# Counting the degree of every source: ScalarE's signs in place of VectorE's one-hot rows

## The chip, the cores and the metric

The kernel runs on one core of a Trainium2 chip. The metric is the device time in microseconds (us) of one execution. Engines are TensorE (PE; PEld is its weight load), VectorE (DVE), ScalarE (ACT), GpSimd (POOL) and SyncE (SP), which issues DMAs.

## The reference, cut to what matters

Two rounds of a graph network and an FFN run over 6250 nodes of 256 numbers, with 100,000 edges (src, dst), sorted by dst and random in src. The second graph round needs, for every node, how often it is a source, plus one for its own loop:

```python
deg = segment_sum(ones_like(src), src, num_segments=N)     # src holds the loops too
deg_rsqrt = rsqrt(deg)
vals = deg_rsqrt[src] * deg_rsqrt[dst]
h = x @ W.T
out = segment_sum(vals[:, None] * h[dst], src, num_segments=N)
```

It comes after the first round's FFN, `y = gelu(sel @ w1 + b1) @ w2 + b2`, with the tanh form of GELU, 1024 hidden columns, and a gate per node.

## The kernel before, in words

The engines are programmed by hand, one block of code for each, and meet at semaphores. Stages are separated by `phase_end` (line 308), which drains an engine and waits for the others; SyncE and GpSimd do not stop at all of them. 6250 nodes are padded to 50 tiles of 128, and the FFNs go over 25 pairs of tiles.

**Stages.** The first edge stage (391 blocks of 256 edges) is followed by its output product, by norms and a top-k, by the first FFN (from 1886 to 2262 us of the profile; here the degrees are counted), by the node products of the second graph round (to 2343), by the second edge stage (from 2535), which gathers rows of `h2` with indirect DMAs issued by POOL, and by the second FFN.

**Beside them POOL sorts the edges.** The edge records have to be ordered by source for the second edge stage. Their positions are computed in the first edge stage, and POOL scatters the records into DRAM with one indirect DMA for each of the 800 columns (`scatter_src`, line 575, its DMA at line 576), the first 259 between its gathers and the other 541 one behind another (lines 595 to 606), with a wait for earlier ones at every 20th. The index column (`pos_all`) and the record column (`rec_all`) lie in SBUF. At the end POOL raises `s_order` (line 609). SyncE has stored the node products by then (`store_h`, line 460), waits at line 461 for `s_order` and loads the ends of the record blocks (lines 415 to 417). VectorE makes windows of them (`windows(1)`), and only then, behind the end of the phase, can the second edge stage load records and gather (line 571).

**The first FFN.** `pair_steps` (line 370) writes out three pairs, loops over 22 in turns of two and ends with a last second layer. For pair q:

- TensorE (`ffn`, line 985) counts the degrees of pair q-1, then does the first layer of pair q, eight chunks of two matmuls into four banks in turn (lines 999 to 1005), then the second layer of pair q-1, 16 matmuls (lines 1007 to 1014). A chunk waits until its bank's last GELU, four chunks back, is done.
- ScalarE (`ffn_act`, line 768) does one GELU of 128x256 for each chunk (line 775).
- VectorE (`ffn1`, line 1476) writes the one-hot rows of pair q, then adds the bias (line 1491), the gated sum (line 1496) and the statistics (line 1148) of pair q-1.

**Counting degrees.** The 100,000 sources lie as 125 partitions x 800 columns; each pair takes 32 columns (`DCOL`). `src_hi` is source // 128, the tile, and `src_lo` source % 128, the position in it, both in bf16. For its 32 columns VectorE writes two one-hot arrays with two `tensor_tensor` compares (line 1481): `ohl`, 125 x 32 x 128, 1 where the position is `src_lo`, and `ohh`, 125 x 32 x 50, 1 where the tile is `src_hi`. Both are double buffered by pair, and VectorE waits for `s_ctrd` before it writes a buffer again. TensorE (`count_degrees`, line 986) multiplies each column's `ohl` (as weights) by its `ohh`; bank 5 sums up over all 800 columns to a table of position by tile, that is the degree of each node. After the last pair VectorE adds 1 and takes the reciprocal (lines 1504 and 1505), and ScalarE takes the root (line 798).

Sign is used before on ScalarE at line 680, in the first stage, with a bias from `rs` chosen by the loop's counter.

Of the kernel before, what the change touches and what calls it, by code (L numbers as in the profile page):

```python
# [26 lines left out]
BF16 = mybir.dt.bfloat16  # L27
I32 = mybir.dt.int32
U32 = mybir.dt.uint32
ALU = mybir.AluOpType  # L30
ACT = mybir.ActivationFunctionType
AX = mybir.AxisListType

P = 128
# [11 lines left out]
TILES = 50  # L46
NPAD = TILES * P
PAIRS = TILES // 2
ROWS, COLS = 125, 800
# [9 lines left out]
def wait(eng, sem, value):  # L59

    if isinstance(value, int) and value <= 0:
        return
    eng.wait_ge(sem, value)
# [26 lines left out]
def gnn_ffn_kernel(nc, x, src, dst, edge_attr, edge_weight, aw_W, aw_b, m1_W, m1_b, m2_W, m2_b,  # L90
# [14 lines left out]
    FCH = w1.shape[1] // P  # L105
# [4 lines left out]
    DCOL = COLS // PAIRS  # L110
# [15 lines left out]
    with ctx:  # L126
# [10 lines left out]
        W = sb("W", [P, 7168])  # L137


        def col(at, dt=F32, n=COLS):  # L140
            v = R[0:ROWS, at:at + n]
            return v if dt is F32 else v.bitcast(dt)

        dst_i, src_i, nxt_i = col(0, I32), col(800, I32), col(1600, I32)
# [10 lines left out]
        mask2 = [col(4400 + k * HEAD, n=HEAD) for k in range(2)]  # L155
        mask2_i = [col(4400 + k * HEAD, I32, n=HEAD) for k in range(2)]
        scan2 = [col(5200 + k * HEAD, n=HEAD) for k in range(2)]
        src_lo, src_hi = col(11392, BF16, COLS // 2), col(11792, BF16, COLS // 2)

        w1_sb = R[:, 0:2048].rearrange("p (k n) -> p k n", k=2)  # L160
        w2_sb = R[:, 2048:4096].rearrange("p (c n) -> p c n", n=H)
# [21 lines left out]
        s50 = W[:, 5420:5420 + 8 * TILES].rearrange("p (k t) -> p k t", k=8)  # L183
        Mq = W[:, 5824:5824 + NQ]
        dcast, vcast = W[:, 6272:6400], W[:, 6400:6528]
        node_i = W[:, 6528:6528 + TILES].bitcast(I32)

        ends = W[0:1, 4096:4096 + 2 * NT].bitcast(I32).rearrange("p (k t) -> p k t", k=2)
# [4 lines left out]
        ohl = [W[:, k:k + DCOL * P // 2].bitcast(BF16).rearrange("p (c n) -> p c n", n=P) for k in (0, 3584)]  # L193
        ohh = [W[:, k + DCOL * P // 2:k + DCOL * (P + TILES) // 2].bitcast(BF16).rearrange("p (c n) -> p c n", n=TILES)
               for k in (0, 3584)]
# [16 lines left out]
        iota_f = sb("iota_f", [P, 512])  # L212
        iota_b = sb("iota_b", [P, P], BF16)
        pidx_i = sb("pidx_i", [P, 1], I32)
        pidx = sb("pidx", [P, 1])
# [92 lines left out]
        def phase_end(eng, k):  # L308

            if k in (2, 3, 4):  # L310
                eng.drain().then_inc(s_middle, 1)
                eng.wait_ge(s_middle, 4 * (k - 1))
            else:
                n = k + 1 if k < 2 else k - 2
                eng.drain().then_inc(s_phase, 1)  # L315
                eng.wait_ge(s_phase, 5 * n)
# [53 lines left out]
        def pair_steps(eng, step):  # L370

            for q in range(3):
                step(q, q % 2, ("L1", "L2") if q else ("L1",))
            with eng.Fori(0, (PAIRS - 3) // 2) as u:
                for j in range(2):
                    step(u * 2 + 3 + j, (1 + j) % 2, ("L1", "L2"))
            step(PAIRS, PAIRS % 2, ("L2",))
# [258 lines left out]
        def _(eng):  # L636
# [128 lines left out]
            eng.wait_ge(s_w2, 80)  # L765
            phase_end(eng, 3)

            def ffn_act(f, func, batches=False):
                def step(q, b):
                    for c in range(FCH):  # L770
                        m = FCH * q + c
                        eng.wait_ge(f["L1"], m + 1)
                        if c == 0:
                            wait(eng, f["L2"], q - 1)
                        eng.activation(Hb[:, b, c, :], bank[c % 4][:, 0:256], func,  # L775
                                       bias=bcol[:, 8 + c:9 + c]).then_inc(f["act"], 1)
                if batches:

                    for q in range(LAG):
                        step(q, q % 2)  # L780
                    with eng.Fori(0, BATCHES - 1) as i:
                        for j in range(BATCH):
                            step(i * BATCH + (LAG + j), (1 + j) % 2)
                            if j == 0:
                                root(i + 5, bass.ds(i * (2 * BATCH), 2 * BATCH))
                    root(BATCHES + 4, slice(2 * (PAIRS - LAG), 2 * (PAIRS - 1)))
                    root(BATCHES + 5, slice(2 * (PAIRS - 1), TILES))
                    return
                for q in range(3):
                    step(q, q % 2)  # L790
                with eng.Fori(0, (PAIRS - 3) // 2) as u:
                    for j in range(2):
                        step(u * 2 + 3 + j, (1 + j) % 2)

            ffn_act(f1, ACT.Gelu_apprx_tanh)
            phase_end(eng, 4)
            eng.wait_ge(s_deg, 1)
            eng.activation(rs[:, :], rs_t[:, :], ACT.Sqrt).then_inc(s_deg, 1)
# [35 lines left out]
        def _(eng):  # L834
# [150 lines left out]
            def ffn(f, degrees=False):  # L985
                def count_degrees(q, b, first=False, last=False):

                    eng.wait_ge(s_ohl, q + 1)
                    for c in range(DCOL):
                        ins = eng.matmul(bank[5][:, 0:TILES], ohl[b][0:ROWS, c, :], ohh[b][0:ROWS, c, :],  # L990
                                         start=(first and c == 0), stop=(last and c == DCOL - 1))
                    ins.then_inc(s_ctrd, 1)

                def step(q, b, do):
                    if degrees and "L2" in do:
                        peeled = isinstance(q, int)
                        count_degrees(q - 1, 1 - b, peeled and q == 1, peeled and q == PAIRS)
                    if "L1" in do:
                        for c in range(FCH):
                            m = FCH * q + c  # L1000
                            wait(eng, f["act"], m - 3)
                            for k in range(2):
                                ins = eng.matmul(bank[c % 4][:, 0:256], w1_sb[:, k, c * P:(c + 1) * P],  # L1003
                                                 XT[:, k, bass.ds(q * 256, 256)], start=(k == 0), stop=(k == 1))
                            ins.then_inc(f["L1"], 1)
                    if "L2" in do:
                        r, d = q - 1, 1 - b
                        eng.wait_ge(f["act"], r * FCH + FCH)
                        wait(eng, f["y"], r - 1)
                        for g in range(2):  # L1010
                            for c in range(FCH):
                                ins = eng.matmul(bank[6 + d][:, g * H:(g + 1) * H], Hb[:, d, c, g * P:(g + 1) * P],  # L1012
                                                 w2_sb[:, c, :], start=(c == 0), stop=(c == FCH - 1))
                        ins.then_inc(f["L2"], 1)
                pair_steps(eng, step)

            ffn(f1, degrees=True)
            phase_end(eng, 4)
            schedule(2)
            node_products(p2)  # L1020
# [34 lines left out]
        def _(eng):  # L1055
# [30 lines left out]
            chain(eng.tensor_scalar(nxt_i, src_i, 7, None, ALU.logical_shift_right))  # L1086
            chain(eng.tensor_copy(src_hi, nxt_i))
            chain(eng.tensor_scalar(nxt_i, src_i, P - 1, None, ALU.bitwise_and))
            chain(eng.tensor_copy(src_lo, nxt_i))
            eng.wait_ge(s_cos, 1)  # L1090
            chain(eng.tensor_scalar(recf[:, :, 2], tmpc, 0.5, 0.5, ALU.mult, ALU.add))
            eng.sem_inc(s_recs, 1)
# [383 lines left out]
            def ffn1(q, b, do):  # L1476
                if "L1" in do:

                    wait(eng, s_ctrd, q - 1)
                    for oh, key, n in ((ohl[b], src_lo, P), (ohh[b], src_hi, TILES)):  # L1480
                        ins = eng.tensor_tensor(oh[0:ROWS, :, :],
                                                iota_b[0:ROWS, 0:n].unsqueeze(1).to_broadcast([ROWS, DCOL, n]),
                                                key[:, bass.ds(q * DCOL, DCOL)].unsqueeze(2)
                                                .to_broadcast([ROWS, DCOL, n]), ALU.is_equal)
                    ins.then_inc(s_ohl, 1)
                if "L2" in do:
                    r, c = q - 1, 1 - b
                    eng.wait_ge(f1["L2"], r + 1)
                    wait(eng, s_x1, r * 2)
                    t3 = tmp.rearrange("p (g n) -> p g n", g=2)  # L1490
                    eng.tensor_tensor(t3, bank[6 + c][:, :].rearrange("p (g n) -> p g n", g=2),
                                      rowC[:, :].unsqueeze(1).to_broadcast([P, 2, H]), ALU.add).then_inc(f1["y"], 1)
                    eng.wait_ge(f1["y"], r + 1)
                    for g in range(2):
                        v = tile_of_x(r * 2 + g)
                        eng.scalar_tensor_tensor(v, tmp[:, g * H:(g + 1) * H], gate[:, bass.ds(r * 2 + g, 1)], v,
                                                 ALU.mult, ALU.add).then_inc(s_x1, 1)
                    for g in range(2):
                        eng.wait_ge(s_x1, r * 2 + g + 1)
                        measure(r * 2 + g, tile_of_x(r * 2 + g), s_stat)  # L1500

            pair_steps(eng, ffn1)
            eng.wait_ge(s_ctrd, PAIRS)
            chain(eng.tensor_scalar(rs_t[:, :], bank[5][:, 0:TILES], 1.0, None, ALU.add))
            chain(eng.reciprocal(rs_t[:, :], rs_t[:, :]))
            phase_end(eng, 4)
            eng.sem_inc(s_deg, 1)
# [185 lines left out]
```

## Time and profile before

| | |
|---|---|
| median of 3 runs | 3994.51 us (3994.24 to 3994.6) |
| the profiled execution: its own time | 3997.2 us |
| its span, first to last instruction | 3995.2 us |
| mean granted TensorE clock | 0.941 of full |
| busy over the span | PE 3284.4, DVE 2614.7, ACT 1357.3, POOL 2516.7 us |
| first FFN, with the counting | 1886 to 2262 us |
| last scatter of POOL | 2517.3 us |

The profile gives one execution. A timeline row starts with the start and the length in us; a group of instructions gives its busy time, the mean of one in ns and the idle time before it with what ended that. Registers, branches and semaphores are not counted as busy. Spans on POOL are rough; the distance from start to start is firm.

### The profile page before, as it was taken

To read this page: it belongs to the slowest core of one execution; us is meant where nothing else is said; L and a number is where in the kernel's file an instruction comes from. 1 tells how busy PE (TensorE), PEld (TensorE's weight loads), DVE (VectorE), ACT (ScalarE), POOL (GpSimd) and SP (SyncE) were. 2 spreads that over 40 slices of the span, in tenths; PEclk is the share of its full clock that TensorE was granted. 3 is DMA by queue.
4 is the path that set the end of the run, shared out by engine and by line. 5 is a ranking of instruction groups with operands and counts; after the bars stand their busy time and mean duration, and the time that the engine had idled before them with its cause. 6 is when DMAs were issued, how large, how long until landed. Compare 5 with 4: busy or idle time off the path is not lost. (4 is left out here: it accounts for less than half of the span.)

```text
span 3995.2 us, 76067 instructions
## 1 busy us (share of the span) xinstructions
PE 3284.4 (82%) x18552; PEld 2794.0 (70%) x18552; DVE 2614.7 (65%) x6627; ACT 1357.3 (34%) x2865; POOL 2516.7 (63%) x2437
## 2 busy tenths in 40 slices
PE   2699999999999999884999840477777777757997
PEld 1499999999999999872888630355555555536886
DVE  7789988888888777687555530466666666662344
ACT  2466666666666666544222220000000000012332
POOL 1055567777777777577888877677777777750000
PEclk9899999999999999995999875799999999988999
DMA  4133333333333333210000010233333333310000
GB/s 120 57 84 84 84 83 84 82 85 83 86 84 84 88 86 84 68 26 1 2 1 1 20 51 1 65 104 104 104 104 104 104 105 104 105 38 24 19 18 27
DMA packets 329241, 265.44 MB, mean 66 GB/s; under 512 B 247988, under 2 KB 277745, under 8 KB 329061
## 3 DMA queue, kind: packets, MB, share of 16 engines
q0 software_dynamic: 100816, 207.58, 18.2%
q1 hardware_dynamic: 222974, 52.96, 6.4%
q10 hardware_dynamic: 5396, 4.32, 0.4%
q8 instruction: 17, 0.28, 0.0%
q14 instruction: 38, 0.31, 0.0%
HBM read 242.08 MB, written 21.99 MB: 66 GB/s over the span
## 5 line engine op out<-in xcount | busy, mean ns | idle before, releaser
L571 POOL DMA_INDIRECT W<-h,erec x1564 | 1538.5, 984 | 766.6 <-issue 364.2
L1035 PE MATMUL bank<-W 128*128 128x256 f32 x3128 | 779.3, 392 | 225.1 <-DMA W<-h,erec 222.6
L1035 PEld LDWEIGHTS bank<-W 128*128 128x128 f32 x3128 | 564.2, 190 | 441.0 <-issue 359.9
L576 POOL DMA_INDIRECT rec_s<-R x541 | 660.7, 1221 | 165.0 <-issue 165.0
L912 PE MATMUL bank<-m_sb,W 128*128 128x256 f32 x3128 | 739.0, 379 | 0.0
L912 PEld LDWEIGHTS bank<-m_sb,W 128*128 128x128 f32 x3128 | 594.2, 190 | 77.3
L1546 DVE SCALAR_TENSOR_TENSOR X<-bank,rs,X 128x256 f32 x782 | 342.5, 479 | 369.3 <-PE bank L1035 368.1
L923 PEld LDWEIGHTS bank<-W 128*128 128x128 f32 x3128 | 410.5, 191 | 21.6 <-DVE W L1321 1.5
L660 ACT ACTIVATE st<-st (+3 forms) x11 | 2.4, 222 | 1241.4 <-DVEq L1168 1241.3
L1293 DVE SCALAR_TENSOR_TENSOR W<-W,bank 128x512 f32<-128x512 f32 x391 | 266.9, 682 | 236.5 <-ACT W L707 230.8
L899 PE MATMUL bank<-W,m1e 101*128 101x128 f32 x3128 | 415.9, 276 | 0.0
L704 ACT ACTIVATE W<-bank 128x512 f32<-128x512 f32 x391 | 233.7, 598 | 526.0 <-PE bank L912 515.3
L923 PE MATMUL bank<-W 128*128 128x64 f32 x3128 | 391.4, 268 | 1.3 <-DVE W L1321 1.3
L899 PEld LDWEIGHTS bank<-W,m1e 101*128 101x128 f32 x3128 | 382.6, 193 | 0.6 <-issue 0.4
L1003 PE MATMUL bank<-XT,R 128*128 (+1 forms) x1600 | 360.4, 384 | 14.5 <-DVEq L315 11.7
L1012 PE MATMUL bank<-R 128*128 128x256 f32 x1600 | 353.4, 379 | 0.0
L1003 PEld LDWEIGHTS bank<-XT,R 128*128 128x128 f32 x1600 | 305.4, 192 | 56.1 <-DVEq L315 11.8
L775 ACT ACTIVATE R<-bank,bcol 128x256 f32<-128x256 f32 x400 | 189.1, 474 | 456.4 <-PE bank L1003 456.4
L1012 PEld LDWEIGHTS bank<-R 128*128 128x128 f32 x1600 | 303.9, 190 | 41.3
L576 POOL DMA_INDIRECT rec_s<-srec,sidx x259 | 263.0, 1015 | 92.5 <-issue 73.2
L1321 DVE SCALAR_TENSOR_TENSOR W<-W 128x512 f32<-128x512 f32 x391 | 266.4, 681 | 0.2
L1308 DVE SCALAR_TENSOR_TENSOR W<-W,bank 128x512 f32<-128x512 f32 x391 | 265.9, 680 | 0.0
(273 smaller groups left out, 3804.0 us busy)
## 6 DMA issues: line engine op xcount, KB each, us to landing
W<-h,erec POOLq DMA_INDIRECT x1564
attr<-in_edge_attr SPq DMA_DIRECT2D x390, 50.0 KB
h<-W SPq DMA_DIRECT2D x100, 128.0 KB, 1.7
rec_s<-R POOLq DMA_INDIRECT x541, 2.1
erec<-rec_d SPq DMA_DIRECT2D x391, 3.0 KB, 1.9
erec<-rec_s SPq DMA_DIRECT2D x391, 3.0 KB, 1.7
X<-in_x SPq DMA_DIRECT2D x1, 6144.0 KB
out_x<-W SPq DMA_DIRECT2D x24, 256.0 KB, 2.1
```

Source lines behind the costliest of these rows:

```text
L571: eng.indirect_dma_start(out=Gt[:, a % GSET, g, :], out_offset=None, in_=table[:, :], in_offset=where).then_inc(s_out[a % GSET], 16)
L576: eng.indirect_dma_start(out=rec_s[:, :], out_offset=bass.IndirectOffsetOnAxis(ap=place, axis=0), in_=record, in_offset=None).then_inc(s_d ...
L899: ins = eng.matmul(bank[2 + b][:, h * 256 + g * P:h * 256 + (g + 1) * P], m1e[:, g, h * P:(h + 1) * P], attrT[0:GRP * GI + 1, b, :], start ...
L912: ins = eng.matmul(bank[4 + b][:, g * H:(g + 1) * H], S1[:, b, k, g * P:(g + 1) * P], m2_sb[:, k, :], start=False, stop=(k == 1 and g == G ...
L923: ins = eng.matmul(bank[6 + b][:, h * P:h * P + width], Mb[:, b, g, h * P:(h + 1) * P], Ob[:, b, g, 0:width], start=(g == 0), stop=(g == G ...
L1003: ins = eng.matmul(bank[c % 4][:, 0:256], w1_sb[:, k, c * P:(c + 1) * P], XT[:, k, bass.ds(q * 256, 256)], start=(k == 0), stop=(k == 1))
L1012: ins = eng.matmul(bank[6 + d][:, g * H:(g + 1) * H], Hb[:, d, c, g * P:(g + 1) * P], w2_sb[:, c, :], start=(c == 0), stop=(c == FCH - 1))
L1035: ins = eng.matmul(bank[b][:, j * H:(j + 1) * H], hot, Gt[:, a % GSET, g, :], start=(g == 0), stop=(g == GRP - 1))
L1293: eng.scalar_tensor_tensor(S1[:, b0, :, :].rearrange("p k n -> p (k n)"), Eb1[:, b0, :], LN_TOP, bank[2 + b0][:, :], ALU.min, ALU.max).the ...
L1308: eng.scalar_tensor_tensor(Eb2[:, b1_, :], Eb2[:, b1_, :], LN_TOP, bank[4 + b1_][:, :], ALU.min, ALU.max).then_inc(e1["max2"], 1)
L1321: eng.scalar_tensor_tensor(Mb[:, b1_, :, :].rearrange("p g n -> p (g n)"), Eb2[:, b1_, :], -LOG2, Gt[:, a1 % GSET, :, :].rearrange("p g n ...
L1546: eng.scalar_tensor_tensor(v, bank[b][:, j * H:(j + 1) * H], rs[:, bass.ds(r + j, 1)], v, ALU.mult, ALU.add).then_inc(e2["add"], 1)
```

## The change: what it does

`ohl` no longer holds one-hot rows but signs, written by ScalarE, one Sign step for each of the pair's 32 columns, four ahead of each GELU. For a source at position p of its tile the step gives sign(j + 0.5 - p) for j = 0 to 127: -1 below p, +1 from p on. VectorE still writes `ohh`. TensorE multiplies and sums as before, so column t of bank 5 holds at row j the sources of tile t at or below j, less those above. Half the difference of rows j and j-1 is the count at j; at row 0 it is half the sum of that row and the tile's total, which `tot[:, 1, :]` has. VectorE builds the difference matrix (`step_d`) after its last pair, copies bank 5 to SBUF, TensorE multiplies once more (50 columns), and VectorE adds the rest. `src_lo` becomes 0.5 - position in f32, as the bias, so it takes 800 columns, and `src_hi` moves behind it. On TensorE the counting goes behind the first layer and waits for the last GELU of its pair as well.

```diff
-        src_lo, src_hi = col(11392, BF16, COLS // 2), col(11792, BF16, COLS // 2)
+        src_lo, src_hi = col(11392), col(12192, BF16, COLS // 2)
+        signed, step_d, step_t = W[:, 6740:6740 + TILES], W[:, 6912:7040], W[:, 7040:7168]
...
-            def ffn_act(f, func, batches=False):
+            def ffn_act(f, func, batches=False, signs=False):
                 def step(q, b):
+                    if signs:
+                        wait(eng, s_ctrd, q - 1)
                     for c in range(FCH):
+                        for k in range(c * DCOL // FCH, (c + 1) * DCOL // FCH) if signs else ():
+                            eng.activation(ohl[b][0:ROWS, k, :], iota_f[0:ROWS, 0:P], ACT.Sign,
+                                           bias=src_lo[:, bass.ds(q * DCOL + k, 1)])
                         m = FCH * q + c
                         eng.wait_ge(f["L1"], m + 1)
...
-            ffn_act(f1, ACT.Gelu_apprx_tanh)
+            ffn_act(f1, ACT.Gelu_apprx_tanh, signs=True)
...
                     eng.wait_ge(s_ohl, q + 1)
+                    eng.wait_ge(f["act"], q * FCH + FCH)
                     for c in range(DCOL):
...
                 def step(q, b, do):
-                    if degrees and "L2" in do:
-                        peeled = isinstance(q, int)
-                        count_degrees(q - 1, 1 - b, peeled and q == 1, peeled and q == PAIRS)
                     if "L1" in do:
...
                             ins.then_inc(f["L1"], 1)
+                    if degrees and "L2" in do:
+                        peeled = isinstance(q, int)
+                        count_degrees(q - 1, 1 - b, peeled and q == 1, peeled and q == PAIRS)
                     if "L2" in do:
...
             ffn(f1, degrees=True)
+            eng.wait_ge(s_ohl, PAIRS + 1)
+            eng.matmul(bank[5][:, 64:64 + TILES], step_d, signed, start=True, stop=True).then_inc(s_ctrd, 1)
...
-            chain(eng.tensor_copy(src_lo, nxt_i))
+            chain(eng.tensor_scalar(src_lo, nxt_i, -1.0, 0.5, ALU.mult, ALU.add))
...
-                    for oh, key, n in ((ohl[b], src_lo, P), (ohh[b], src_hi, TILES)):
-                        ins = eng.tensor_tensor(oh[0:ROWS, :, :],
-                                                iota_b[0:ROWS, 0:n].unsqueeze(1).to_broadcast([ROWS, DCOL, n]),
-                                                key[:, bass.ds(q * DCOL, DCOL)].unsqueeze(2)
-                                                .to_broadcast([ROWS, DCOL, n]), ALU.is_equal)
-                    ins.then_inc(s_ohl, 1)
+                    eng.tensor_tensor(ohh[b][0:ROWS, :, :],
+                                      iota_b[0:ROWS, 0:TILES].unsqueeze(1).to_broadcast([ROWS, DCOL, TILES]),
+                                      src_hi[:, bass.ds(q * DCOL, DCOL)].unsqueeze(2)
+                                      .to_broadcast([ROWS, DCOL, TILES]), ALU.is_equal).then_inc(s_ohl, 1)
...
+            chain(eng.tensor_scalar(step_t, iota_f[:, 0:P], -1.0, None, ALU.add))
+            chain(eng.tensor_scalar(step_t, step_t, pidx[:, 0:1], 0.5, ALU.is_equal, ALU.mult))
+            chain(eng.scalar_tensor_tensor(step_d, ident[:, :], 0.5, step_t, ALU.mult, ALU.subtract))
+            chain(eng.tensor_scalar(c1[:, 1:2], pidx[:, 0:1], 0.0, 0.5, ALU.is_equal, ALU.mult))
+            chain(eng.tensor_scalar(rs_t[:, :], tot[:, 1, :], c1[:, 1:2], 1.0, ALU.mult, ALU.add))
             eng.wait_ge(s_ctrd, PAIRS)
-            chain(eng.tensor_scalar(rs_t[:, :], bank[5][:, 0:TILES], 1.0, None, ALU.add))
+            chain(eng.tensor_copy(signed, bank[5][:, 0:TILES]))
+            eng.sem_inc(s_ohl, 1)
+            eng.wait_ge(s_ctrd, PAIRS + 1)
+            chain(eng.tensor_tensor(rs_t[:, :], bank[5][:, 64:64 + TILES], rs_t[:, :], ALU.add))
```

## Rows read from the trace of the kernel before

**Rows 1.** Busy us by stage: length, PE, PEld, DVE, ACT, POOL, clock, DMA share, GB/s.

```profile
1886.00:2262.00 376.00, 371.25 (x2400) 326.41 (x2400) 209.46 (x179) 97.13 (x202) 316.52 (x196) 0.99 0.02 1
...
2343.00:2518.00 175.00, 0.00 (x0) 0.00 (x0) 0.00 (x0) 0.00 (x0) 133.21 (x138) 0.51 0.03 2
```

**Rows 2.** Waits of SyncE, 1500 to 2600 us: total, times, longest.

```profile
SPq L461 <- POOLq L609: 176.7, 1, 176.7
```

**Rows 3.** Timeline, last scatter to first gather.

```profile
2517.34 0.97 POOL L576 DMA_INDIRECT rec_s<-R  x1 [0.30 <-issue]
...
2535.13 0.98 POOL L571 DMA_INDIRECT W<-h,erec  x1 [16.82 <-DMA erec<-rec_s]
```

**Rows 4.** Instruction groups, the FFN stage and the 158 us behind it: POOL's scatters.

```profile
L576 POOL DMA_INDIRECT rec_s<-R x196 | 317.4, 1620 | 59.8 <-issue 59.8
...
L576 POOL DMA_INDIRECT rec_s<-R x124 | 120.7, 973 | 37.8 <-issue 37.8
```

**Rows 5.** Timeline of POOL in the FFN stage.

```profile
1955.73 0.97 POOL L576 DMA_INDIRECT rec_s<-R  x1 [0.30 <-issue]
1957.01 0.97 POOL L576 DMA_INDIRECT rec_s<-R  x1 [0.30 <-issue]
1958.28 5.16 POOL L576 DMA_INDIRECT rec_s<-R  x1 [0.30 <-issue]
1963.74 1.43 POOL L576 DMA_INDIRECT rec_s<-R  x1 [0.30 <-issue]
...
1971.85 1.17 POOL L576 DMA_INDIRECT rec_s<-R  x1 [0.31 <-issue]
```

**Rows 6.** Timeline of VectorE over the same time.

```profile
1955.71 0.69 DVE L1491 TENSOR_TENSOR W<-bank,rowC 128x512 f32<-128x512 f32 x1 [6.24 <-PE bank L1012]
...
1958.17 6.16 DVE L1481 TENSOR_TENSOR W<-iota_b,R 125x4096 bf16<-125x4096 bf16 x2
1970.43 0.69 DVE L1491 TENSOR_TENSOR W<-bank,rowC 128x512 f32<-128x512 f32 x1 [6.11 <-PE bank L1012]
1971.30 0.88 DVE L1496 SCALAR_TENSOR_TENSOR X<-W,gate,X 128x256 f32 x2 [0.17 <-DVE W L1491]
```

**Rows 7.** Groups by shape, FFN stage: the one-hot writes.

```profile
L1481 DVE TENSOR_TENSOR W<-iota_b,R 125x4096 bf16<-125x4096 bf16 x25 | 110.4, 4416 | 0.4 <-SPq L311 0.2
...
L1481 DVE TENSOR_TENSOR W<-iota_b,R 125x1600 bf16<-125x1600 bf16 x25 | 45.5, 1818 | 0.0
```

**Rows 8.** Groups by shape, ScalarE, whole span.

```profile
L698 ACT ACTIVATE W<-bank 128x512 f32<-128x512 f32 x391 | 234.0, 598 | 19.4 <-PE bank L899 2.8
...
L680 ACT ACTIVATE R<-R,rs 125x800 f32<-125x800 bf16 x50 | 47.7, 955 | 1.5 <-ACT R L680 0.2
...
L669 ACT ACTIVATE XT<-bank 128x256 f32 x44 | 15.5, 383 | 8.0 <-PE bank L862 7.5
...
L775 ACT ACT_TABLE_LOAD x7 | 9.0, 1283 | 89.0 <-PE bank L1003 64.2 <-PE bank L1012 24.8
```

**Rows 9.** ScalarE steps back to back, and line 756's register steps.

```profile
1704.40 0.84 ACT L732 ACTIVATE W<-bank,bcol 128x256 f32<-128x256 f32 x2 [1.36 <-PE bank L952]
...
1814.44 0.60 ACT L756 ACTIVATE W<-X,st 128x256 f32 x1 [0.27 <-DVE X L1423]
1814.95 0.36 ACT L761 ACTIVATE XT<-bank 128x256 f32 x1
...
L756 ACTq FUSED_REGOPS  x88: 46/73/94, 1794.2 to 1837.0; - x88
```

**Rows 10.** Timeline of all engines, one first layer and its GELUs.

```profile
1956.24 7.15 PE L1003 MATMUL bank<-XT,R 128*128 x32
...
1957.46 0.47 ACT L775 ACTIVATE R<-bank,bcol 128x256 f32<-128x256 f32 x1 [8.28 <-PE bank L1003]
...
1959.11 0.47 ACT L775 ACTIVATE R<-bank,bcol 128x256 f32<-128x256 f32 x1 [0.39 <-PE bank L1003]
```

**Rows 11.** Line 1088 at the start: ns least/median/most.

```profile
L1088 DVE TENSOR_SCALAR R<-R x1: 578/578/578, 35.1 to 35.1; 125x800 int32<-125x800 int32 x1
```

## The prediction

> **What bounds the kernel now.** I began with the stage that the change touches, the first FFN, and asked who is last when it and the next stage end. The table by stage [rows 1] shows TensorE busy for 371.25 of 376 us in the FFN stage, with its clock granted in full (0.99): inside the stage TensorE is the bound. From 2343 to 2518, behind the node products, it does nothing for 175 us while POOL alone works. The SyncE waits say the same in one line [rows 2]: line 461, which loads the record ends once all records are scattered, waits 176.7 us for POOL's line 609, having stored the last node tile before. The timeline there [rows 3] has POOL's last scatter at 2517.34 and the first gather of the second edge stage at 2535.13. So the path through this stretch is POOL's stream of scatters (line 576), and the FFN lies beside it with 176.7 us to spare. What makes the FFN longer costs nothing up to there; what makes the scatters shorter moves everything after 2517 forward.
>
> POOL's own rows [rows 4] show what to look at: 196 scatters in the FFN stage take 317.4 us, 1620 ns each; the 124 after it 120.7 us, 973 ns each, and undelayed ones start 1.28 us apart (1955.73, 1957.01) [rows 5]. At 972 ns the 196 would take 190.5 us, so 126.9 us of the stage is delay, 5.08 us for each of the 25 pairs.
>
> The two engines' timelines side by side [rows 5, 6] name the cause. VectorE runs the two one-hot writes of line 1481 from 1958.17 for 6.16 us; the scatter begun at 1958.28 takes 5.16 us instead of 0.97 and the next 1.43. The delay ends with each of the two writes: the first, 4.42 us long [rows 7], ends at 1962.59 and the scatter 0.85 later; the second ends at 1964.33 and the scatter 0.84 later. So a scatter needs something about 0.12 us after it starts, and waits for VectorE to release it. The small case fits too: the two steps of line 1496 (both operands in SBUF) end at 1972.18, the scatter begun at 1971.85 takes 1.17. Line 1491, which reads PSUM, delays nothing: it runs at 1955.71, the scatter of 1955.73 takes 0.97.
>
> The Trainium skill (SBUF — State Buffer, Who interferes with whom) speaks both ways. A VectorE instruction with two SBUF inputs contends with a GpSimd instruction that reads SBUF, but it infers that `tensor_tensor` does not stall descriptor generation. By the first the change helps POOL; by the second it would do nothing there. The trace shows `tensor_tensor` holding an indirect DMA issue, 5.16 against 0.97 us.
>
> **The change, part by part.**
>
> *Removed: VectorE's write of 125x4096*, 25 times 4.42 us [rows 7]. VectorE is not the bound; the worth lies in POOL. *Kept: the write of 125x1600*, 1.82 us. Alone it holds a scatter for 1.82 less the time until the next scatter needs its access, which is anything from 0 to 1.28: so 0.54 to 1.82 us per pair. I take the middle, 1.18, since the trace has no such write alone. (A share by length of the present 5.0 would give 1.45, inside these bounds.) Line 1496's delays, of the kind of the 1.17 us scatter [rows 5], 0.2 us in each of 14 pairs and so 2.8 us, I leave. Delay after: 25 x 1.18 + 2.8 = 32.3 us. **Gain on POOL's path: 126.9 - 32.3 = 94.6 us**; bounds 25 x 0.54 and 25 x 1.82 give 110.6 and 78.6. The number of scatters, the wait on every 20th and the later stages stay; the last scatter moves from 2517 to about 2423. What is late next is the FFN's path, with 176.7 - 94.6 = 82.1 us left if nothing else changed.
>
> *Added: 32 Sign steps per pair on ScalarE*, 125x128 each, with a bias from SBUF at an address from the loop's register. No row has one, so both bounds: Sign at 125x800 with such a bias takes 955 ns, and 512 against 256 columns cost 598 - 383 = 215 ns more, 0.84 each [rows 8]; so 955 - 672 x 0.84 = 391 ns. A successor starts early: two steps of line 732, shaped and fed like the 0.47 us GELUs [rows 10], take 0.84, so they are 0.37 apart, 0.10 less than their length [rows 9]. That gives 0.29 per sign (floor: line 669, 256 columns from PSUM without a bias operand, brought to 128, 383 - 107 = 276 ns, less 100: 0.18). The ceiling is no overlap plus an address computation of its own for each, 73 ns as those of line 756: 0.46. I take 0.29, as after line 756's step of 1814.44, 0.60 long and with addresses from a register, the next starts at 1814.95, 0.51 later.
>
> Four signs and a GELU are then 4 x 0.29 + 0.37 = 1.53 us, eight times 12.2 us, within the pair's 14.72 (line 1491 at 1955.71 and 1970.43) [rows 6]. But they are not spread evenly. TensorE's first layer takes 0.86 us a chunk (a GELU of 0.47 and 0.39 idle before it [rows 10]) over four banks, and a GELU begins 0.36 after its chunk's end (first matmul 1956.24, first GELU 1957.46). The eighth chunk needs the fourth GELU, which ends at 0.86 + 0.36 + 0.37 + 3 x 1.53 = 6.2 us against a need at 7 x 0.86 = 6.0. With the crossing some 0.3 us per pair: 8 us, and 5 for the first two pairs, where signs stand before the first GELUs. At 0.46 a chunk is 2.21, the pair 17.7 and ScalarE the bound: 25 x 2.96 + 5 = 79 us. With the tail's 3, below, that is 16 us, or 82 at the ceiling, where the two paths would end together.
>
> *Moved: the counting matmuls* go behind the first layer and wait for the last GELU of their pair as well, which guards the signs. Behind them queues the second layer, which needs the same GELU, so the wait adds nothing. The 32 matmuls keep their shape and so their cost. *Added on ScalarE is a wait* for the counts of the pair before last, ahead of the signs and so of the pair's GELUs: TensorE ends those counts right after the first layer of the last pair, while ScalarE is still four chunks of 1.53 us behind. It costs nothing while that holds.
>
> *Tail of the stage:* six more VectorE steps of at most 128 columns, each under the 0.58 us of line 1088's 800 [rows 11], one 50-column matmul and two crossings like the 0.36 above: at most 5 us, I take 3. They lie on the FFN's path, covered by the rest of the 82 us; without cover they cost just that. *At the start* a cast of 800 columns becomes an arithmetic step; line 1088 beside it, such a step, takes 0.58 us in all, so the difference lies within half a us either way. I take 0.
>
> **Sum.** The profiled execution took 3997.2 us for a span of 3995.2: 3997.2 - 94.6 = 3902.6. The median of the runs, 3994.5, is 2.7 lower, so **3900 us**. (By what the Trainium skill's SBUF page infers for `tensor_tensor`, it would be 3994.5.)
>
> **The rivals.**
>
> *The FFN's path becomes last.* For: ScalarE goes from 97 of 376 us busy [rows 1] to over 0.8 of the stage, and any slower sign lands on TensorE. Against: even 0.46 stays inside. At 0.50 per sign a pair is 18.96 us, the path grows by 25 x 4.24 + 8 = 114, and the gain is 176.7 - 114 = 63: 3932. Chance 0.10.
>
> *No effect on POOL.* The removed write is not what holds the scatters, or the remaining one holds them as long; the FFN's growth is covered: 3994. Against: each delay ends with its write [rows 5, 6]. Chance 0.04. What the Trainium skill infers for `tensor_tensor`, above, would come out this way.
>
> *Slower: table loads.* If Sign isn't served by the table that GELU has loaded, each of the 200 chunks gets two loads of 1.283 us [rows 8]. A chunk is then 1.53 + 2.57 = 4.1, the pair 32.8 us, the path 25 x 18.1 + 8 = 460 longer, 176.7 of it covered: 3994.5 + 283 = 4278. It decides from 6.9 us per pair on, (176.7 - 3) / 25, so from some seven loads a pair, (6.9 + 2.5) / 1.283, with 14.72 - 12.2 = 2.5 free on ScalarE; by its pace alone, from 0.58 us a sign. For: no row has Sign beside GELU. Against: Sign ran between Copy steps, and line 680 has no load [rows 8]. Chance 0.03. The Trainium skill (ScalarE: Activation LUTs, Table sets: the hidden batching unit) says that cheap functions appear in every set, though its list there doesn't name sign.
>
> *A larger gain* than the bounds, 0.03: the kept write slips between scatters.
>
> **How the numbers follow.** My forecast has 0.80. Its bounds are 3884 to 3916, and line 1496's 2.8 us may go or double: 3881 to 3919. A little of the first rival belongs in: 3880 to 3925. Faster by over 0.2% (8 us, about what a measurement can tell): forecast, first rival and larger gain, 0.93; within it 0.04; slower 0.03.
>
> **What would show it.** In the FFN stage scatters of mean near 1.1 us; POOL's last scatter near 2423; SyncE's line 461 waiting 60 to 75 us; 800 ScalarE steps near 390 ns, 0.29 apart, one table load in the stage; the pair 14.9 to 15.2 us. Wrong if line 461 hardly waits (first rival), if scatters stay near 1.6 us (second), or if loads repeat at line 775 (third).

## The result, and the profile after

| | before | after |
|---|---|---|
| median of the runs beside each other | 3994.38 us | 3887.64 us |
| profiled execution: span | 3995.2 us | 3885.9 us |
| ScalarE busy | 1357.3 us | 1569.3 us |
| VectorE busy | 2614.7 us | 2506.2 us |
| last scatter of POOL | 2517.34 us | 2412.28 us |
| first gather behind it | 2535.13 us | 2430.03 us |

The ratio is 0.9736, with a 95% interval of 0.9719 to 0.9752: 107 us faster, with 3900 forecast and 3880 to 3925 as its range. Lines have moved; 576 is now 577, 461 is 462, 775 is 781 (the signs are 775), 1481 is 1489, 1491 is 1498 and 1496 is 1503; the kernels with added matmuls have the last three at 1492, 1501 and 1506.

The waits of SyncE, as in [rows 2], 1500 to 2600 us: POOL is still last, and the FFN's path now has 60.4 us to spare where it had 176.7.

```profile
SPq L462 <- POOLq L610: 60.4, 1, 60.4
```

The groups of the FFN stage and what directly follows, 1886 to 2290 us, by shape: the scatters as in [rows 4], the new signs, the GELUs and the write that is left as in [rows 7].

```profile
L577 POOL DMA_INDIRECT rec_s<-R x299 | 313.5, 1049 | 91.1 <-issue 91.1
L775 ACT ACTIVATE W<-iota_f,R 125x128 bf16<-125x128 f32 x800 | 255.3, 400 | 46.9 <-SPq L312 46.9
...
L781 ACT ACTIVATE R<-bank,bcol 128x256 f32<-128x256 f32 x200 | 93.5, 468 | 60.5 <-PE bank L1007 60.5
L1489 DVE TENSOR_TENSOR W<-iota_b,R 125x1600 bf16<-125x1600 bf16 x25 | 45.3, 1815 | 0.4 <-SPq L312 0.2
...
L781 ACT ACT_TABLE_LOAD x1 | 1.3, 1283 | 0.0
```

An undelayed scatter takes 0.969 us in this execution, so 299 of them 289.7, and 23.8 us of the stage are delay, 0.95 per pair, where there were 126.9. The other gain lies there and nowhere else: from the last scatter (105.1 us earlier) to the first gather (105.1 earlier) nothing has changed. 103.1 of the 105.1 are the delay; some 2 are the scatters' own pace, 1.273 us from start to start here (nine from 1966.49 to 1977.95) and 1.276 in the trace of before; among the runs below, kernels with the very same scatters show now the one and now the other. The profiled spans differ by 4.2 more, in the second edge stage: its gathers take 994.2 us in the trace of before and 989.9 here, and from 985 to 993 in the traces below, where that stage's code is the same. The medians do not show this difference.

POOL's timeline, as in [rows 5], and VectorE's, as in [rows 6], over two pairs:

```profile
1962.86 0.96 POOL L577 DMA_INDIRECT rec_s<-R  x1 [0.30 <-issue]
1964.13 2.05 POOL L577 DMA_INDIRECT rec_s<-R  x1 [0.30 <-issue]
1966.49 0.96 POOL L577 DMA_INDIRECT rec_s<-R  x1 [0.30 <-issue]
...
1979.23 1.77 POOL L577 DMA_INDIRECT rec_s<-R  x1 [0.30 <-issue]
```

```profile
1961.07 0.69 DVE L1498 TENSOR_TENSOR W<-bank,rowC 128x512 f32<-128x512 f32 x1 [10.81 <-PE bank L1019]
...
1963.51 1.83 DVE L1489 TENSOR_TENSOR W<-iota_b,R 125x1600 bf16<-125x1600 bf16 x1
1976.02 0.69 DVE L1498 TENSOR_TENSOR W<-bank,rowC 128x512 f32<-128x512 f32 x1 [10.68 <-PE bank L1019]
...
1978.34 1.81 DVE L1489 TENSOR_TENSOR W<-iota_b,R 125x1600 bf16<-125x1600 bf16 x1
```

One scatter per pair is held until the write ends and takes 0.84 us from there: 1963.51 + 1.83 = 1965.34, and the scatter ends at 1966.18; 1978.34 + 1.81 = 1980.15, and the scatter ends at 1981.00. The pair is 14.95 us long.

ScalarE's timeline in a pair, 1961 to 1969 us:

```profile
1961.84 0.47 ACT L781 ACTIVATE R<-bank,bcol 128x256 f32<-128x256 f32 x1 [2.63 <-PE bank L1007]
1962.21 1.26 ACT L775 ACTIVATE W<-iota_f,R 125x128 bf16<-125x128 f32 x4
1963.38 0.45 ACT L781 ACTIVATE R<-bank,bcol 128x256 f32<-128x256 f32 x1
1963.73 1.27 ACT L775 ACTIVATE W<-iota_f,R 125x128 bf16<-125x128 f32 x4
```

Four signs take 1.17 us from the first to the GELU behind them, 0.29 each, and a chunk 1.52 (1963.38 to 1964.90 is the same again). Each sign inside the loop does have an address computation of its own, and it is hidden: four signs of the first pair, written out without it, take the same 1.17 us (1894.75 to 1895.92).

```profile
L775 ACT ACTIVATE W<-iota_f,R x800: 385/400/438, 1887.2 to 2256.3; 125x128 bf16<-125x128 f32 x160
L775 ACTq FUSED_REGOPS  x704: 46/46/75, 1924.6 to 2252.8; - x176
```

ScalarE idles for 2.63 us in every pair shown and waits for TensorE, so it is not the bound of the stage. The one table load of the stage stands ahead of its first GELU; Sign and the tanh GELU alternate 200 times without another.

### The profile page after: what moved, and what is told of

It reads as the page before. It is cut to its first block and busy times, and to the rows that moved or that the text cites. A ratio compares the mean times of both kernels' runs of the same rounds, so it can differ in the third digit from the quotient of the medians.

```text
span 3885.9 us, 77527 instructions
## 1 busy us (share of the span) xinstructions
PE 3291.4 (85%) x18554; PEld 2791.8 (72%) x18554; DVE 2506.2 (64%) x6608; ACT 1569.3 (40%) x3665; POOL 2400.8 (62%) x2437
## 5 line engine op out<-in xcount | busy, mean ns | idle before, releaser
L572 POOL DMA_INDIRECT W<-h,erec x1564 | 1521.8, 973 | 772.1 <-issue 374.6
L577 POOL DMA_INDIRECT rec_s<-R x541 | 555.8, 1027 | 164.9 <-issue 164.9
L1302 DVE SCALAR_TENSOR_TENSOR W<-W,bank 128x512 f32<-128x512 f32 x391 | 266.6, 682 | 237.6 <-ACT W L708 231.9
L775 ACT ACTIVATE W<-iota_f,R 125x128 bf16<-125x128 f32 x800 | 255.3, 400 | 46.9 <-SPq L312 46.9
```

The source lines that it names most:

```text
L572: eng.indirect_dma_start(out=Gt[:, a % GSET, g, :], out_offset=None, in_=table[:, :], in_offset=where).then_inc(s_out[a % GSET], 16)
L577: eng.indirect_dma_start(out=rec_s[:, :], out_offset=bass.IndirectOffsetOnAxis(ap=place, axis=0), in_=record, in_offset=None).then_inc(s_d ...
L775: eng.activation(ohl[b][0:ROWS, k, :], iota_f[0:ROWS, 0:P], ACT.Sign, bias=src_lo[:, bass.ds(q * DCOL + k, 1)])
L1302: eng.scalar_tensor_tensor(S1[:, b0, :, :].rearrange("p k n -> p (k n)"), Eb1[:, b0, :], LN_TOP, bank[2 + b0][:, :], ALU.min, ALU.max).the ...
```

## The experiments

There are five theories. **Theory 1**: VectorE's write holds POOL's scatters, because both of its inputs lie in SBUF, and this hold is the whole gain; **1a** says that the scatters fall into step with the pair, **1b** that they meet the write at random. **Theory 2**: the write does not hold them. **Theory 3**: it holds them by its length or form. **Theory 4**: every matmul added to the stage costs time. **Theory 5**: it holds them by the type of its input. Each run was compared with the kernel before on the same chip: the removal, both first runs with an input in PSUM and ScalarE's added work with 3992.5 us; the changed kernel again, 16 and 32 more matmuls and the counting moved back with 3995.8; the control for the type, 48 more matmuls with the changed kernel beside them, and the last run with 3991.9.

### Only the removal, without the signs

```diff
-                    for oh, key, n in ((ohl[b], src_lo, P), (ohh[b], src_hi, TILES)):
+                    for oh, key, n in ((ohh[b], src_hi, TILES),):
...
+            for k in range(2):
+                chain(eng.memset(ohl[k][0:ROWS, :, :], 1.0))
             pair_steps(eng, ffn1)
```

> The kernel before, with VectorE's write of 125x4096 left out (both of its buffers are set to 1.0 once ahead of the stage, so the degrees are not the reference's) and no signs on ScalarE. It separates what the removal is worth from what the signs cost. Theory 1, the removed write's hold on POOL is the whole effect and the signs are covered: 3880 to 3900 us, as with the change. Theory 1a, the scatters fall into step with the pair: a hold delays by what is left of the pair's 14.72 us after eleven cycles of 1.276, 0.68 us, so 17 us in all and 3994.4 - 124.3 + 17 = 3887; theory 1b, random phase, 1.18 a pair: 3900. Theory 2, POOL isn't held by this write: 3994.

3881.5 us, ratio 0.9722 (0.9706 to 0.9738), last scatter at 2402.1. The groups of 1880 to 2262 us:

```profile
L576 POOL DMA_INDIRECT rec_s<-R x287 | 296.0, 1031 | 87.5 <-issue 87.5
```

296.0 - 287 x 0.969 = 17.9 us of delay, 0.72 per pair: 1a had 0.68 and 1b 1.18. So the removal by itself brings the gain, and Theory 2 falls. The 10 us between the last scatters of this kernel and of the changed one are 5.9 of hold and the rest mostly an earlier start of the scatters (1687.7 against 1692.9), in a stage that the edit does not touch. The 5.9 are what the signs take back: they lengthen the pair from 14.72 to 14.95 us, and the hold per pair from 0.72 to 0.95. The ratios, 0.9722 and 0.9736, are too close to show it.

### Both writes kept, but with one input in PSUM

```diff
-                                                iota_b[0:ROWS, 0:n].unsqueeze(1).to_broadcast([ROWS, DCOL, n]),
+                                                bank[4][0:ROWS, 0:n].unsqueeze(1).to_broadcast([ROWS, DCOL, n]),
...
+            chain(eng.tensor_copy(bank[4][:, 0:P], iota_f[:, 0:P]))
             pair_steps(eng, ffn1)
```

> The kernel before with both one-hot writes kept, but their node numbers read from a PSUM bank (f32, copied there once) instead of SBUF: one SBUF input in place of two. Theory 1, a second SBUF input is what holds the scatter: no scatter is delayed by line 1481, last scatter near 2393, 3994.4 - 124 = 3870 us, below the changed kernel. Theory 3, what holds is the length or form of the write (bf16, compare, SBUF output): 3994, scatters at 1620 ns as before.

3862.9 us, ratio 0.9674 (0.9657 to 0.969). The groups of 1886 to 2262 us:

```profile
L576 POOL DMA_INDIRECT rec_s<-R x294 | 286.5, 974 | 89.6 <-issue 89.6
...
L1481 DVE TENSOR_TENSOR W<-bank,R 125x4096 bf16<-125x4096 f32 x25 | 110.4, 4415 | 0.3
...
L1481 DVE TENSOR_TENSOR W<-bank,R 125x1600 bf16<-125x1600 f32 x25 | 45.4, 1815 | 0.0
```

The writes take 4415 and 1815 ns, as before, and hold nothing: 294 scatters in the time of 196, 974 ns each. What is left, 286.5 - 294 x 0.968 = 1.9 us, lies with the gated sum (line 1496), both of whose inputs are still in SBUF. Where such writes run, scatters come and go unhurt:

```profile
1958.33 6.16 DVE L1481 TENSOR_TENSOR W<-bank,R 125x4096 bf16<-125x4096 f32 x2
```

```profile
1958.93 0.97 POOL L576 DMA_INDIRECT rec_s<-R  x1 [0.31 <-issue]
1960.21 0.97 POOL L576 DMA_INDIRECT rec_s<-R  x1 [0.30 <-issue]
1961.48 0.96 POOL L576 DMA_INDIRECT rec_s<-R  x1 [0.30 <-issue]
```

The first edit took VectorE's work away; this one leaves all of it and gains more, since it frees the smaller write too. What cost 107 us was not VectorE's time but the place of its inputs. The result is 7 us below the expected 3870: some 2.7 are POOL's faster pace (the last scatter starts 127.7 us earlier, with 125.0 of hold gone), 2 are in the kernel before, which was at 3992.5 on this chip, and 1 is hold that the expectation had left in.

### A control for the type

The PSUM copy is f32 where the SBUF one was bf16. Here the node numbers are read as f32 from SBUF (`iota_f` for `iota_b`).

> The kernel before with the node numbers of both one-hot writes read as f32 from SBUF, as the PSUM version reads f32: a control for the type. Theory 1, the second SBUF input holds the scatter: 3993 us, scatters at 1620 ns. Theory 5, in the PSUM version it was the type: 3863.

3992.3 us, ratio 1.0001 (0.9992 to 1.0011). The groups of 1886 to 2262 us:

```profile
L576 POOL DMA_INDIRECT rec_s<-R x196 | 316.9, 1617 | 59.7 <-issue 59.7
```

The same as before, so the place of the input decides and not its type. Theory 5 falls here, as Theory 3 did with the run above.

### The changed kernel with its last write reading PSUM

The same edit in the changed kernel, for line 1489.

> The changed kernel, its remaining write of 125x1600 reading the node numbers from PSUM. Theory 1: its hold of 0.96 us a pair goes, 3887.6 - 24 = 3864 us, last scatter near 2389, and SyncE waits some 36 us for POOL. Theory 3: 3888.

3864.2 us, ratio 0.9674 (0.9658 to 0.969); last scatter at 2388.6, SyncE's wait 38.9 us. The hold of 23.8 us was all that was left to gain there. Signs or no signs, the scatters then run at their own pace.

### More work for ScalarE

```diff
+                        if signs:
+                            eng.wait_ge(s_cos, 2 * m + (TILES + 1))
+                            for v in (m2_sb.rearrange("p k n -> p (k n)"), attr.rearrange("p a n -> p (a n)")[:, 0:512]):
+                                eng.activation(v, iota_f[:, :], ACT.Copy).then_inc(s_cos, 1)
                         eng.wait_ge(f["L1"], m + 1)
```

> The changed kernel with two more copies of 128x512 on ScalarE ahead of each GELU of the first FFN. It asks what is last once ScalarE is slower. By the slack of 60.4 us: a chunk is 4 x 0.293 + 0.36 + 2 x 0.53 = 2.59 us, the pair 20.7, the FFN's path 25 x 5.8 = 145 us longer, 85 more than the slack: 3972 us (3960 to 3985), and SyncE hardly waits for POOL. If the FFN's path is not next, or the slack is not what the wait says: 3888.

3968.4 us, ratio 0.9942 (0.9925 to 0.9959). The pair is 20.53 us, and SyncE no longer waits for POOL: its stores of node products (SPq L404) run until 2496, POOL's last scatter starts at 2423.7. The slack read from one wait told the time within 4 us of the expected 3972. This is also what the first rival would have looked like.

### Does the hold follow the pair's length?

After each pair's hold, the scatters start again from the end of VectorE's write, and the next write comes a fixed pair later. If whole cycles of 1.273 us lie between (the expectations have 1.2715), the hold is the remainder, the same every time or in turns, and no average over phases. The next three kernels add 16, 32 and 48 counting matmuls per pair that nobody reads, on TensorE, which is not on the path (the 48 go round the same 32 columns):

```diff
                     eng.wait_ge(f["act"], q * FCH + FCH)
+                    for c in range(16):
+                        eng.matmul(bank[4][:, 0:TILES], ohl[b][0:ROWS, c, :], ohh[b][0:ROWS, c, :],
+                                   start=True, stop=True)
                     for c in range(DCOL):
```

> The changed kernel again, beside the next three on the same chip: 3885 to 3890 us.

> The changed kernel with 16 more counting matmuls per pair, into a bank nobody reads: TensorE's pair grows from 14.95 to 15.45 us, 12.5 us over the stage, all within the 60 us that the FFN has to spare. Theory 1a, scatters in step with the pair: the write's hold is the pair less eleven cycles of 1.2715 us, 15.45 - 13.99 = 1.46 in place of 0.96, so the time grows by 12 us, to 3900. Theory 1b, random phase: no change, 3888.

> The same with 32 more matmuls: the pair is 15.94 us, 25 us over the stage, still covered. Theory 1a: twelve cycles now fit, the hold is 15.94 - 15.26 = 0.68, so the time falls by 7 us, to 3881, although there is more work. Theory 1b: 3888.

The changed kernel measured 3888.5 us (ratio 0.9733, 0.972 to 0.9747), with 16 more 3898.9 (0.9759, 0.9746 to 0.9773), with 32 more 3906.0 (0.9774, 0.9761 to 0.9788). The second met 1a; the third was expected to fall to 3881 and rose. Sixteen matmuls cost 0.41 us and not 0.50, so its pair is 15.77 us and not 15.94: twelve cycles of this trace's 1.276 leave 0.46, and the write can't hold a scatter for so little (1.82 - 1.28 = 0.54 at least). It stays at eleven, with 1.7 us of hold, of which the gated sum (line 1506 here) makes 0.11 to 0.22: its first step starts at 2121.57 and takes 0.48, and the scatter of 2121.71 ends at 2122.90, 0.85 after it. POOL's timeline with 32 more:

```profile
2106.04 1.08 POOL L577 DMA_INDIRECT rec_s<-R  x1 [0.31 <-issue]
2107.43 2.48 POOL L577 DMA_INDIRECT rec_s<-R  x1 [0.30 <-issue]
...
2121.71 1.19 POOL L577 DMA_INDIRECT rec_s<-R  x1 [0.31 <-issue]
2123.20 2.60 POOL L577 DMA_INDIRECT rec_s<-R  x1 [0.30 <-issue]
```

That made a sharper test: 48 more have to bring the time down again, against Theory 4.

> The changed kernel again, beside the next three on the same chip: 3885 to 3890 us.

> The changed kernel with 48 more counting matmuls per pair, where 32 gave 3906 us and 16 gave 3899. An extra 16 has cost 0.41 us, so the pair is 16.18 us. Theory 1a, in step: 11 cycles would leave 2.1 us of hold, more than write and gated sum hold together on any pair so far, 12 leave 16.18 - 12 x 1.273 = 0.90; the time falls again to 3888, with SyncE waiting some 30 us. Theory 4, every matmul added costs time: 3913 or more. Theory 1b, random phase: 3893.

3882.8 us, ratio 0.9724 (0.9711 to 0.9737), beside 3886.2 (0.9729, 0.9716 to 0.9742) for the changed kernel: the two ratios can't be told apart, and the expected 3888 was 5 us too high, 2 of them in the changed kernel on this chip. More work than the kernel at 3906 (0.9774), and 20 us or so less time, so Theory 4 falls; the FFN's path grows all the while (SyncE's wait is down to 28.5 us). POOL's groups over the whole stage, which ends later with each kernel (from 1886 to 2290, 2295 and 2305 us), in the order 16, 32, 48; that of the changed kernel stands above:

```profile
L577 POOL DMA_INDIRECT rec_s<-R x292 | 316.3, 1083 | 89.0 <-issue 89.0
```

```profile
L577 POOL DMA_INDIRECT rec_s<-R x291 | 322.2, 1107 | 88.8 <-issue 88.8
```

```profile
L577 POOL DMA_INDIRECT rec_s<-R x312 | 325.0, 1042 | 95.1 <-issue 95.1
```

With the undelayed length of each trace (0.969, 0.972 and 0.969 us) taken off as above:

| kernel | pair, us | cycle, us | whole cycles | left over | hold measured, per pair |
|---|---|---|---|---|---|
| removal alone | 14.72 | 1.273 | 11 | 0.72 | 0.72 |
| changed | 14.95 | 1.273 | 11 | 0.95 | 0.95 |
| 16 more | 15.36 | 1.274 | 11 | 1.35 | 1.33 |
| 32 more | 15.77 | 1.276 | 11 | 1.73 | 1.57 |
| 48 more | 16.18 | 1.274 | 12 | 0.89 | 0.91 |

The 32 row's mean holds the first pairs, which are not in step yet; its timeline has 0.11 + 1.51 and 0.22 + 1.63. Theory 1b gives 1.18 for all five and falls. The kernel with more work for ScalarE fits too: its pair of 20.53 us less 15 cycles of 1.273 is 1.43, and its holds are 1.57 in one pair and 0.19 + 1.11 in the next.

The kernel before was in step as well, over two pairs. The pair behind that of [rows 5, 6]:

```profile
1973.33 6.42 POOL L576 DMA_INDIRECT rec_s<-R  x1 [0.30 <-issue]
```

```profile
1972.76 6.14 DVE L1481 TENSOR_TENSOR W<-iota_b,R 125x4096 bf16<-125x4096 bf16 x2
```

Here one scatter is held through both writes, to 0.85 us behind the second. With 0.97 each taken off, the four held scatters of the two pairs (5.16, 1.43, 1.17 and 6.42 us) have 10.3 us of hold; two pairs of 14.72 less 15 cycles of 1.276 leave 10.3.

### The counting back ahead of the first layer

`count_degrees` is called before the first layer again, as it was, with its new wait kept.

> The changed kernel with the counting matmuls back ahead of the first layer, with their wait for the last GELU kept. The last GELU of the pair before ends some 2.5 us before they start, so nothing waits: 3888, pair still 14.95 us. Rival, the move was needed: the pair and the stage grow, covered up to 60 us, seen in the stage and not in the time.

3891.8 us, ratio 0.9733 (0.972 to 0.9747), the pair 14.95 us, hold the same (299 scatters, 1048 ns). The move is worth nothing that these runs can tell.

### The version that beats both

> The kernel before with the one-hot writes reading PSUM, again, beside the changed kernel: 3863 us, 25 below the changed one.

Beside the changed kernel at 3886.2 (0.9716 to 0.9742), the kernel before with the PSUM operand ran in 3861.4 us, ratio 0.9672 (0.9659 to 0.9685). One copy and one changed operand make it 25 us faster than the changed kernel, without ScalarE's 800 signs, the second matrix and the longer tail.

## Why the prediction was right, point by point

- **The path.** Reading SyncE's wait for POOL first made the rest follow: TensorE is 99% busy inside the stage, and yet the time is POOL's. One sentence went too far, "What makes the FFN longer costs nothing up to there": with 58 to 60 us still to spare, 16 and 32 more matmuls cost 10 and 17 us, since the pair's length sets the hold. In the change itself that is 5.9 us, for the 0.23 us by which the signs lengthen the pair.
- **The hold.** 126.9 us of delay were there, and the removed write made most of it: shown by taking the write away and by moving its operand. "The delay ends with each of the two writes" is true of the pair that was read; in the next, one scatter is held through both.
- **The hold of the kept write** is the term that was mis-sized. The prediction took "the middle, 1.18, since the trace has no such write alone". It was 0.95, and line 1503 gave almost nothing where 2.8 us were left for it: 23.8 against 32.3 us. The middle of 0.54 to 1.82 supposes random meetings, and they are in step. The trace had what was needed: a pair of 14.7 to 15.0 us less eleven cycles of 1.276 leaves 0.7 to 1.0. Of the miss, 107 against 94.6, this is 8.5 us; the rest is 2 us of POOL's pace and what runs differ by.
- **The signs.** 0.29 us apart as forecast, from Sign at 800 columns less the columns, less the overlap; length 400 ns for 391; a chunk 1.52 for 1.53; the pair 14.95 within 14.9 to 15.2. The address computations, which the ceiling had charged at 73 ns, take 46 and run beside the signs.
- **The slack.** 82.1 - 16 = 66 us were forecast for SyncE's wait, 60.4 came: POOL gained 10 us more, and the FFN's path grew by 176.7 - 105.1 - 60.4 = 11 and not 16.
- **The rivals.** Table loads did not come. The Trainium skill (ScalarE: Activation LUTs, Table sets: the hidden batching unit) says that cheap functions are in every set; for Sign, which it does not name there, beside the tanh GELU this trace agrees, one load of 1283 ns in the stage. What the Trainium skill infers of `tensor_tensor` (SBUF — State Buffer, Who interferes with whom), that it leaves descriptor generation alone, does not hold for the issue of an indirect DMA here: 5.16 us against 0.97. The Trainium skill's rule beside it, two SBUF inputs against a GpSimd instruction that reads SBUF, fits all runs here. Which step of the issue is held, the reading of its index column or another, no run shows.

## What to carry to other kernels

Before asking what an instruction costs its own engine, look at what it does to the engine on the path: a VectorE compare with both operands in SBUF stopped POOL's indirect DMAs for as long as it ran, and with one operand in PSUM it ran just as long and stopped none. When one engine holds another once per loop turn, don't average over phases: take the turn and subtract whole cycles of the held engine, as many as leave a remainder between the write's length less one cycle and its length (here 0.54 to 1.82 us, with a little more where a second short hold comes just before); that remainder is the hold. Then a longer turn can be faster, and work off the path can cost as much as on it: 0.41 us more in each of 25 pairs is 10.3 us, and the time grew by 10.4.

## What the runs showed that was not expected

- The stream of scatters locks to the pair of an engine off the path: the pair at 14.95, 15.36, 15.77 and 16.18 us gives 3888, 3899, 3906 and 3883 us.
- The kernel before needs no change of engine: 130 us of its time (3991.9 to 3861.4) went with one operand and one copy.
- Sixteen more of the counting matmuls (125x128 weights, 50 columns, bf16) lengthen the pair by 0.41 us, 26 ns each. The trace shows the 32 together as 0.98 us, which misled the expectations: the next line's first matmul starts 0.82 us after them (1967.91 and 1968.73), and 0.82 / 32 is 26 ns.
